# Splitting the last experts' weights inside the expert loop, and only after the scatter has ended

**Profile.** The page is one execution under the profiler, slowest core; times in us unless marked ns, Lnnn a source line. Parts: engine busy times, 40 slices in busy tenths (PEclk is TensorE's granted clock), DMA queues, the critical chain, the costliest instruction groups (busy, mean ns, idle before and its releaser), DMA issues. The chain is left out here.

```text
span 1459.4 us, 24823 instructions
## 1 busy us (share of the span) xinstructions
PE 1203.0 (82%) x7148; PEld 1004.3 (69%) x7148; DVE 945.4 (65%) x2206; ACT 709.5 (49%) x1337; POOL 583.4 (40%) x608
## 2 busy tenths in 40 slices
PE   5997599999898799962999379739766599999997
PEld 2884389889787499961888258617535478787785
DVE  6546768887565277755666567537656666667765
ACT  3445446666543455424565254317543355555553
POOL 4205524335000132445233242445527066666674
PEclk9997869999799899985999697659858589999998
DMA  7999001110000220004111470013232064434443
GB/s 203 230 211 163 22 26 41 38 43 6 1 1 2 79 88 2 12 19 127 42 50 30 128 175 23 30 44 83 74 108 90 7 145 123 109 124 118 123 119 101
DMA packets 115314, 115.19 MB, mean 79 GB/s; under 512 B 17141, under 2 KB 82300, under 8 KB 115218
## 3 DMA queue, kind: packets, MB, share of 16 engines
q1 hardware_dynamic: 109250, 104.64, 28.6%
q0 software_dynamic: 4544, 8.47, 1.7%
q10 hardware_dynamic: 1424, 0.92, 0.2%
HBM read 74.44 MB, written 34.16 MB: 74 GB/s over the span
## 5 line engine op out<-in xcount | busy, mean ns | idle before, releaser
L3094 POOL TENSOR_TENSOR e_h<-e_h,e_gate 128x512 f32<-128x512 f32 x128 | 187.7, 1483 | 136.1 <-DVE e_h L3146 90.1
L3151 DVE TENSOR_TENSOR e_h_low<-e_h,e_h_high 128x512 fp32r<-128x512 f32 x132 | 117.5, 890 | 76.0 <-ACT e_h_high L3081 75.9
L3081 ACT ACTIVATE e_h_high<-e_h 128x512 fp32r<-128x512 f32 x132 | 83.5, 632 | 98.2 <-POOL e_h L3094 90.4
L2550 POOL DMA_INDIRECT sorted_y<-zT,e_zb x78 | 75.6, 970 | 126.9 <-DVE zT L2708 114.3
L1698 PE MATMUL u_ps_o<-u_vaug,u_pT 128*128 128x72 f32 x768 | 102.6, 279 | 0.0
L1698 PEld LDWEIGHTS u_ps_o<-u_vaug,u_pT 128*128 128x128 f32 x768 | 98.6, 201 | 0.9
L3146 DVE TENSOR_TENSOR e_h<-e_s,e_ps_b 128x512 f32<-128x512 f32 x132 | 89.4, 678 | 13.4 <-ACT e_s L3066 8.4
L550 POOL DMA_INDIRECT sorted<-w_rows,w_index x64 | 69.7, 1089 | 67.2 <-DVE w_index L456 37.7
L3066 ACT ACTIVATE e_s<-e_ps_a 128x512 f32<-128x512 f32 x132 | 77.7, 589 | 30.9 <-PE e_ps_a L2142 27.8
L1622 POOL TENSOR_TENSOR u_kbd<-u_keys,groupmask 96x512 fp32r<-96x512 f32 x60 | 62.9, 1068 | 72.3 <-PE u_ps_s L1680 43.3
L1725 ACT ACTIVATE u_sm<-u_sm 128x512 f32<-128x512 f32 x96 | 60.5, 630 | 55.2 <-DVE u_sm L1757 54.3
(11 more groups left out here) (571 smaller groups left out, 3615.0 us busy)
## 6 DMA issues: line engine op xcount, KB each, us to landing
e_gate<-gates_by_expert SPq DMA_DIRECT2D x256, 128.0 KB, 3.0
sorted<-blank SPq DMA_DIRECT2D x2, 8775.0 KB, 68.6
a_q<-q_part SPq DMA_DIRECT2D x24, 256.0 KB, 6.7
w_raw<-in_L1w SPq DMA_DIRECT2D x24, 256.0 KB, 4.4
e_zb<-sorted SPq DMA_DIRECT2D x78, 65.0 KB, 1.8
w_rows<-sorted_y SPq DMA_DIRECT2D x16, 256.0 KB, 5.1
u_qs<-s_q SPq DMA_DIRECT2D x16, 192.0 KB, 2.6
u_keys<-s_k SPq DMA_DIRECT2D x8, 384.0 KB, 3.5
```

The lines of the kernel that those rows point to most:

```text
L2550: nc.gpsimd.indirect_dma_start(out=y_dram, out_offset=bass.IndirectOffsetOnAxis(ap=at, axis=0), in_=y[j % NY][:, :], in_offset=None, bound ...
L3081: nc.scalar.activation(h_parts[k % 3][0][:, :], h[k % 3][:, :], ACT.Copy).then_inc(high_ready, 1)
L3094: nc.gpsimd.tensor_tensor(h[c % 3][:, :], h[c % 3][:, :], gate[pair % SLOTS][:, :], ALU.mult)\
L3151: nc.vector.tensor_tensor(h_parts[k % 3][1][:, :], h[k % 3][:, :], h_parts[k % 3][0][:, :], ALU.subtract).then_inc(low_ready, 1)
```

**Starting point.**

- median of 3 runs: 1452.5 us
- profiled execution: 1461.19 us, span 1459.4 us
- PE / DVE / ACT / POOL busy over the span: 82% / 65% / 49% / 40%
- granted TensorE clock, 685 to 689 us: 0.63
- granted TensorE clock, 689 to 693 us: 0.80
- granted TensorE clock, 697 to 735 us: 1.00
- PE busy, 705 to 735 us: 30.00 of 30.00 us
- w_raw loads, issue to landing, min / median / max: 2.6 / 3.8 / 4.9 us

**Computes.**

```python
def _L1_ffn_ref(x, gate_w, w1, w3, w2):
    logits = jnp.einsum('btd,de->bte', x, gate_w)
    probs = jax.nn.softmax(logits, axis=-1)
    expert_weights, expert_indices = jax.lax.top_k(probs, TOP_K)      # TOP_K = 2
    expert_weights = expert_weights / expert_weights.sum(-1, keepdims=True)
    out = jnp.zeros_like(x)
    for i in range(w1.shape[0]):                                      # 8 experts
        wi = jnp.where(expert_indices == i, expert_weights, 0.0).sum(-1)
        h = jax.nn.silu(jnp.einsum('btd,df->btf', x, w1[i])) * jnp.einsum('btd,df->btf', x, w3[i])
        out = out + jnp.einsum('btf,fd->btd', h, w2[i]) * wi[..., None]
    return out
```

**Modification.** In the width-512 stage, VectorE makes the low parts of experts 1 to 3 only once all scatters have landed, and makes those of experts 4 to 7 at the ends of the turns j = 0 to 3 of its block loop. ScalarE makes the high parts of experts 2 to 4 before its loop and those of experts 5 to 7 at the ends of its turns j = 0 to 2. SyncE loads expert 4 where it did, and experts 5 to 7 after the rows of the first two batches (6 blocks) and ahead of those of the third. The width-256 stage is as it was.

```diff
--- before.py
+++ after.py
@@ -2430,8 +2430,8 @@
         for e in range(self.RAW):
             self.load(sp, e)
 
-    def later_loads(self, sp):
-        for e in range(self.RAW, SORT_E):
+    def later_loads(self, sp, first=None, stop=SORT_E):
+        for e in range(first or self.RAW, stop):
             sp.wait_ge(self.low_made, e - self.RAW + 1)
             self.load(sp, e)
 
@@ -2476,6 +2476,7 @@
     E = SORT_E
     NZ, NY = 4 if F == 512 else 6, 4
     UPS, DOWNS = (2, 1) if F == 512 else (3, 2)
+    HELD = 4
     sorted_dram, y_dram = drams
     scattered, y_stored = signals
     with ExitStack() as stack:
@@ -2519,10 +2520,12 @@
         @block.sync
         def _(sp):
             if not weights.split_ahead:
-                weights.later_loads(sp)
+                weights.later_loads(sp, stop=HELD + 1)
             sp.wait_ge(router.table_ready, 1)
             sp.wait_ge(scattered, 16 * PICKS * TILES)
             for q in range(BATCHES):
+                if q == 2 and not weights.split_ahead:
+                    weights.later_loads(sp, HELD + 1)
                 if q >= NZ:
                     for j in range((q - NZ) * BATCH, (q - NZ + 1) * BATCH):
                         sp.wait_ge(*stored(j))
@@ -2638,7 +2641,7 @@
             act.wait_ge(scratch_ready, 1)
             nc.scalar.activation(scratch[:, :], scratch[:, :], ACT.Silu)
             if not weights.split_ahead:
-                for e in range(2, E):
+                for e in range(2, HELD + 1):
                     weights.make_high(act, e)
 
             def z_part(q):
@@ -2669,6 +2672,8 @@
                         act.wait_ge(y_ready, k - 1)
                     nc.scalar.activation(part[k % 2][:, :], ps_y[k % DOWNS][:, D:2 * D], ACT.Copy,
                                          scale=zb[k // BATCH % NZ][:, k % BATCH, D:D + 1]).then_inc(part_ready, 1)
+                if not weights.split_ahead and HELD + 1 + j < E:
+                    weights.make_high(act, HELD + 1 + j)
 
         @block.vector
         def _(dve):
@@ -2679,7 +2684,8 @@
             router.dve(dve, TILES + 5)
             router.dve(dve, TILES + 6)
             if not weights.split_ahead:
-                for e in range(1, E):
+                dve.wait_ge(scattered, 16 * PICKS * TILES)
+                for e in range(1, HELD):
                     weights.make_low(dve, e)
 
             def z_part(q):
@@ -2708,6 +2714,8 @@
                     nc.vector.scalar_tensor_tensor(out=y[k % NY][:, :], in0=ps_y[k % DOWNS][:, 0:D],
                                                    scalar=zb[k // BATCH % NZ][:, k % BATCH, D:D + 1],
                                                    in1=part[k % 2][:, :], op0=ALU.mult, op1=ALU.add).then_inc(y_ready, 1)
+                if not weights.split_ahead and HELD + j < E:
+                    weights.make_low(dve, HELD + j)
             for g in range(GROUPS):
                 dve.wait_ge(y_back[g], 16 * PICKS)
                 for k in range(PICKS):
```

**Forecast.** The scatter was taken to bound the path, with TensorE idle until its last row landed, and TensorE the blocks. Some 6.4 us saved less 5.4 given back left about 1 us gained: 1451.5 us, range 1445 to 1457.

**After the run.** New time over old: 0.9955, so close to no change.

The changed kernel took 1446.25 us in the median of 16 runs (1435.1 to 1458.61), the kernel before 1452.32 us (1445.78 to 1461.76); the ratio is 0.9955, 95% interval 0.9937 to 0.9974, so 2.6 thousandths to 6.3 thousandths faster. The middle of the interval is inside the band of 0.5%, its far end is not, and the median is inside the predicted range of 1445 to 1457. The ratio leaves out executions over 1.5% above the fastest of their kernel (one of the changed kernel's 16), and so does the fit further down. The profiled execution took 1444.78 us (span 1443.0 us). The forecast had only 1 us of gain as its likeliest case, where this ratio stands for 6.5 us.

What follows compares the result with a forecast made beforehand.

Steps and rivals of the forecast that it cites:

- The main cause: At the scatter: VectorE's low parts hold GpSimd's issue (6.75 us against 0.97); moving them saves 5.8, some 6.4 us in all.
- No cost of the low parts behind the scatter: Behind the scatter: low parts of experts 1 to 3, 5.3 us, fit into the wait for the first rows.
- The give-back: In the first blocks: ScalarE's wait and longer turns make the fifth block 5.4 us later than a plain 6.4 us shift.
- a plain shift by 6.4 us: From the scatter on: everything behind it would start 6.4 us earlier if nothing were given back.
- ScalarE's wait for expert 5's weights: After the first block: ScalarE stands from near 687 to 690 us for the late load, costing about 2.9 us.
- the longer turns: In three or four blocks: with a split, ScalarE needs about 3.3 us, VectorE about 3.7, against 2.75; cost about 2.5.
- The clock in the first blocks: TensorE, with gaps of a few us while warming up, may stay longer at its lower clock, taking the 1 us gain away.
- late weights that cost nothing: Favourable case in the first blocks: expert 5's late load costs nothing, the whole 6.4 us stays, time 1446 us.

Runs made afterwards that it cites:

- changed, without the wait: The changed kernel with VectorE's wait for the scatter removed, so low parts of experts 1 to 3 run during it again: 1451.24 us, ratio 0.9997.

**Why the prediction was right, and which of its terms was mis-sized.**

**What happened, in short.** VectorE's subtractions had held one of GpSimd's scatter issues for 5.8 us, and the change freed it, so that the last scatter came 6.5 us earlier. The split that was moved into the block loop gave 2.8 to 3.4 us of the first block's 6.2 back. "Lead" means here by how much sooner a block's first activation on ScalarE starts than in the kernel before, both counted from the low part of expert 0, which lies ahead of the change. At the eighth block the lead was 2.8 and 3.4 us in two profiles of the changed kernel, and 0.5 us more against a second profile of the kernel before.

**The main cause was named rightly: VectorE's subtractions held GpSimd's scatter.** In the kernel before, one scatter issue took 6.75 us and most of its neighbours 0.97, under VectorE's run of low parts; the change took this away, and the last scatter came 6.5 us earlier (forecast: 6.4). Two runs show which of the coinciding things did it. With the subtractions of experts 1 to 3 put back alone ahead of the scatter's end, one issue took 5.01 us again, with the DMA engines idle from 669 to 671 us, in its middle, and the kernel took 1451.24 us, ratio 0.9997. With the DMA engines 91 to 95% busy and VectorE idle, every issue took 0.97 us. The SBUF — State Buffer page of the Trainium skill states, under "Who interferes with whom", that a VectorE instruction with two SBUF inputs contends with a GpSimd instruction that reads SBUF. The trace agrees in so far as these subtractions read two SBUF tiles, the scatter takes its rows' indices from SBUF, and it was held for 5.78 us; which port or lock is at work no run here shows. The same section infers that this kind of VectorE instruction does not stall descriptor generation. For an indirect issue the measured 6.75 and 5.01 us decide otherwise.

**No cost of the low parts behind the scatter: right.** They run from 674.68 to 679.97 us in the trace of the changed kernel, and the first rows' low part, which VectorE makes next, starts at 680.97 after 0.99 us of idle time.

**The give-back was forecast at 5.4 us at the fifth block and measured at 3.6, and at 2.0 in the second profile.** Against a plain shift by 6.4 us, the lead was 2.8 us at the fifth block in the first profile and 4.4 in the second; by the eighth block 3.6 and 3.0 us were given back. Of the two terms, ScalarE's wait for expert 5's weights was sized well: a cost of 2.9 us forecast, a wait of 2.66 measured (2.10 in the second profile), 2.4 us of lead lost between the first and second blocks (1.8). The step that failed is the other term, the longer turns, forecast at 2.5 us on top: from the second block to the eighth they cost 1.05 us (3.83 to 2.78). Two things made it too large. VectorE's turns with a split took 3.40, 3.19 and 3.22 us after the wait, not the 3.7 of the forecast. And the sum added the two terms as if they followed one another, where they overlap: while ScalarE stood for the load, VectorE made expert 4's low part at 685.29 us and then sat idle for 1.57 us, so that this part cost nothing:

```profile
688.69 0.69 DVE L2701 TENSOR_TENSOR e_h<-e_h,e_ps_b 128x512 f32<-128x512 f32 x1 [1.57 <-ACT e_h L2659]
```

With the high parts made a turn later the wait was gone, the second block kept 6.4 us of lead, VectorE had no idle time behind this part, and the turns took 2.5 us of the lead by the eighth block (3.9 left). That this equals the forecast 2.5 is in part luck, as 0.40 us of it is a wait of VectorE for ScalarE that only this variant has. With the loop's split and its loads left out, the whole 6.4 us stayed, so the split is all of the give-back.

**The clock in the first blocks: possible, and nothing to be seen of it.** The forecast said that gaps in TensorE's work might hold it at the lower clock and take the gain away again. In the first profile of the changed kernel the granted clock was 0.85 from 689 to 693 us and 0.73 from 693 to 697; in the second it was 1.00 in both. From the second block to the eighth the lead fell by 1.05 us with this lapse and by 1.04 without (4.40 to 3.36). The 0.6 us between the two leads at the eighth block were there at the second block already, where ScalarE had stood 2.66 and 2.10 us for the load.

**The time.** The forecast was 1451.5 us, the measured 1446.25, inside the range but only 1.25 us from its lower end; a change within 0.5% was given 0.79 and came, though the interval reaches to 0.9937. The median agrees with the 1446 that was named for late weights that cost nothing, and this is chance: in the traces they did cost 1.8 to 2.4 us. Of the first ratio's 6.5 us, the width-512 stage accounts for 2.8 to 3.8 in the traces. The rest is best read as the clock in later stages and not as the change, though that is argued and not shown: two profiles of the unchanged kernel differ by 9.9 us between the 39th block and the third layer's scatter, where TensorE's granted clock from 890 to 906 us was 0.69 in one and 1.00 in the other, and the changed kernel showed 1.00 in one profile and 0.53 in the other, 5.6 us apart. Run a second time, the changed kernel had a ratio of 0.9987 (0.9958 to 1.0016), which also holds 2.8 to 3.4 us, 0.9977 to 0.9981; the first interval, 0.9937 to 0.9974, ends just short of it. A least-squares fit over all runs whose clock is listed (without the single run with extra traffic), with one time for each kernel and one slope on the run's mean clock, tells the same:

```
                          runs   mean us   mean clock   us at clock 0.890 (standard error)
before                     58    1451.1     0.8897       1450.9 (0.3)
changed                    27    1447.8     0.8909       1448.7 (0.5)
changed, without the wait  10    1452.3     0.8896       1451.9 (0.7)
high parts a turn later    10    1444.8     0.8938       1448.3 (0.8)
no split in the loop       10    1444.1     0.8923       1446.2 (0.8)
slope: 0.001 of clock goes with 0.93 us
```

By the plain means the changed kernel is 3.3 us faster (standard error 1.2), as much as the traces show for the stage. At one clock it is 2.2 us faster (0.5), and the kernels stand in the order of their leads in the traces (-2.0, 2.8 to 3.4, 3.9 and 6.4 us), though the second and third are no further apart than their errors. The fit takes away any clock that the change itself gains, and is then a lower reading. What stays open is whether the change moves how often the later lapse occurs; eight profiles are too few to say.

**What to carry to other kernels.**

When an indirect DMA issue takes several times its neighbours' time, look at what VectorE does just then: a back-to-back run of SBUF-to-SBUF subtractions held GpSimd here to the end of the run, and moving that run behind the last issue gave all of it back. Work that is moved into a pipelined loop costs what the fullest engine's turn exceeds the pace by (here 3.2 to 3.4 against 2.75 us, for three turns, as the fourth low part fell into a wait), and a wait that blocks an engine's queue beside it overlaps with this: 2.4 us for the wait and 2.1 to 2.5 for the turns alone were 3.4 together. A difference of 0.5% between two programs should be told stage by stage from an anchor just ahead of the change, with a second profile of the unchanged kernel, before a later stage's gain is believed.

**What was not expected of the hardware.**

- The hold lasts as long as the run, not as long as one instruction: VectorE made eight subtractions in a row of 0.67 to 1.21 us each, and the issue that began under the first of them ended 0.85 us after the last (6.75 us); with six in a row it took 5.01 us and ended 0.86 us after the last.
- Pairs of the same subtractions with idle time before them hold little or nothing. In the kernel before, behind the run, an issue that began 0.03 us after the start of such a pair took 0.97 us, and the three after it 1.43, 1.18 and 0.97 (the longest in the second profile 1.88). In the changed kernel's block loop the longest was 1.19 us in either profile. What sets the two cases apart was not tested.

```profile
677.53 1.28 DVE L2459 TENSOR_TENSOR w_low<-w_raw,w_high 128x1024 fp32r<-128x1024 f32 x1 [1.13 <-ACT w_down L2454]
677.56 0.97 POOL L550 DMA_INDIRECT sorted<-w_rows,w_index  x1 [0.30 <-issue]
```

- An issue that began just before the run was untouched: with the subtractions put back, the one at 665.96 us took 0.97 us though the first subtraction began at 666.11.
- Busy DMA engines didn't lengthen an issue, but its rows landed later, in the one profile of this: with 91 to 95% DMA share VectorE was released by the last scatter 4.1 us after its issue began (675.03 - 670.95), where it was 2.4 us in the changed kernel (674.68 - 672.30).
- The same kernel lost 9.9 us around one attention stage where the granted clock lapsed, and not in another execution with the same instructions.
